# A new order of all four engines' steps in six local-attention layers

## The edit

TensorE's step begins with the value products of the tile before, the q projection, the weighting of the tile two back (now in two calls), and the k projection; then come four transposes of q and k with the per-sequence products between, and then scores and the transposes of the probabilities. The step of before had the k projection and the values, then transposes, both score groups, the weighting and the q projection of two tiles on. `project(0, ...)` moves from two tiles ahead to one, and the first feed-forward product leaves the ring for a `proj` bank. The per-sequence products change banks and lags.

VectorE starts its step with the norms, then reduces the scores; the sums and reciprocals of the softmax move behind them into the same step. GpSimd adds the second half of a tile's rotary products only after it has scaled the first, where before both additions came in the step ahead. For both q and k the squares now come before VectorE's products. ScalarE's loop follows the new order of what it empties and is left out below. In the diff lines removed from the step loops are left out, since the kernel above has them; in these loops a "+" line can be one that only moved.

```diff
-LAST_STEP = NT + 5
+LAST_STEP = NT + 6
 
 
 def ring_order():
 
     out = []
     for g in range(-1, LAST_STEP + 1):
-        mine = [(f"T{i}", g) for i in (2,)]
-        if g % TILES == 3:
-            mine += [("up", (g - 7) // TILES)]
-        mine += [("V0", g), ("V1", g), ("T3", g), ("P0", g - 1), ("P1", g - 1), ("O0", g - 1), ("O1", g - 1),
-                 ("T0", g + 1), ("T1", g + 1)]
-        out += [(name, k) for name, k in mine if 0 <= k < (NSEQ if name == "up" else NT)]
+        mine = [("V0", g - 1), ("V1", g - 1), ("O0", g - 2), ("O1", g - 2), ("T0", g), ("T1", g), ("T2", g), ("T3", g),
+                ("P0", g - 1), ("P1", g - 1)]
+        out += [(name, k) for name, k in mine if 0 <= k < NT]
...
-            def weigh(k):
-
-                pe.wait_ge(ring_free, RING["P1", k] + 1)
-                pe.wait_ge(moved, (k + 1) * 7 * 16)
+            def weigh(k, half):
+
+                if half == 0:
+                    begin("O0", k)
+                    begin("O1", k)
+                    pe.wait_ge(ring_free, RING["P1", k] + 1)
+                    pe.wait_ge(moved, (k + 1) * 7 * 16)
                 banks = [ring_bank(f"O{i}", k)[:, :].rearrange("p (q k) -> p q k", q=PAIRS) for i in range(2)]
                 pe.sem_inc(pe_passed, 1)
                 last = [None, None]
-                for p in range(PAIRS):
+                for p in range(4 * half, 4 * half + 4):
                     for odd in range(2):
                         for i in range(2):
                             for s in range(2):
...
                                     banks[i][64 * b:64 * b + 64, p, 32 * odd:32 * odd + 32],
                                     v[64 * s:64 * s + 64, :], pT[64 * s:64 * s + 64, p, 32 * w:32 * w + 32],
                                     start=True, stop=True)
-                for i in range(2):
-                    last[i].then_inc(ring_full, 1)
+                if half:
+                    for i in range(2):
+                        last[i].then_inc(ring_full, 1)
...
             for g in STEPS:
                 j = g % TILES
                 up, rest = seq_at(g, 7), seq_at(g, 8)
+                if rest is not None:
+                    proj_emptied(1, g)
+                    feed_up(proj_bank(1, 1), 1).then_inc(gelu_full, 1)
+                if tile(g - 1):
+                    values(g - 1, 0)
+                    values(g - 1, 1)
+                if tile(g + 1):
+                    if j == 0 and rest is not None:
+                        pe.wait_ge(gelu_done, 3 * rest + 1)
+                    if j == 0 and seq_at(g, 4) is not None:
+                        pe.wait_ge(attn_added, 2 * seq_at(g, 4) + 1)
+                    if j == 1 and seq_at(g, 9) is not None:
+                        pe.wait_ge(gated, 3 * seq_at(g, 9) + 2)
+                    if j == 2 and seq_at(g, 6) is not None:
+                        pe.wait_ge(attn_added, 2 * seq_at(g, 6) + 2)
+                    if j == 3 and up is not None:
+                        pe.wait_ge(var_read, up + 1)
+                    project(0, g + 1)
+                if rest is not None:
+                    pe.wait_ge(gelu_done, 3 * rest + 2)
+                    feed_up(proj_bank(1, 1), 3).then_inc(lin_full, 1)
+                    feed_up(proj_bank(1, 0), 2).then_inc(gelu_full, 1)
+                if seq_at(g, 10) is not None:
+                    feed_down(seq_at(g, 10), g)
+                if tile(g - 2):
+                    weigh(g - 2, 0)
+                    weigh(g - 2, 1)
+                if tile(g + 1):
+                    if rest is not None:
+                        pe.wait_ge(gelu_done, 3 * rest + 3)
+                        pe.wait_ge(gated, 3 * rest + 1)
+                    if j == 1 and seq_at(g, 9) is not None:
+                        pe.wait_ge(gated, 3 * seq_at(g, 9) + 3)
+                    if j == 2 and seq_at(g, 10) is not None:
+                        pe.wait_ge(ffn_read, seq_at(g, 10) + 1)
+                    project(1, g + 1)
+                if rest is not None:
+                    proj_emptied(0, g + 1)
+                    feed_up(proj_bank(0, 1), 4).then_inc(lin_full, 1)
+                if tile(g):
+                    transpose_qk(g, 0)
+                if seq_at(g, 6) is not None:
+                    mean(seq_at(g, 6), g)
+                if seq_at(g, 3) is not None:
+                    output(seq_at(g, 3), 0, g)
+                if tile(g):
+                    transpose_qk(g, 1)
+                if up is not None:
+                    spread(up, g)
                 if tile(g):
                     mask_scores(g)
+                if seq_at(g, 5) is not None:
+                    output(seq_at(g, 5), 1, g)
+                if tile(g):
                     transpose_qk(g, 2)
+                    transpose_qk(g, 3)
+                    score(g, 0)
+                if rest is not None:
+                    pe.wait_ge(gated, 3 * rest + 1)
+                    proj_emptied(1, g + 1)
+                    feed_up(proj_bank(1, 1), 5).then_inc(lin_full, 1)
+                if tile(g - 1):
+                    transpose_probs(g - 1, 0)
+                if seq_at(g, 6) is not None:
+                    variance(seq_at(g, 6), g)
                 if up is not None:
                     pe.wait_ge(w1_in, 16 * (up // BATCH + 1))
                     pe.wait_ge(h_done, up + 1)
+                    feed_up(proj_bank(0, 0), 0).then_inc(gelu_full, 1)
                 if tile(g - 1):
                     transpose_probs(g - 1, 1)
                 if tile(g):
                     score(g, 1)
 
...
             def squares_of(c, k):
 
-                if c:
-                    act.wait_ge(proj_full, 2 * k + 2)
-                else:
-                    act.wait_ge(turned_done, 2 * k + 1)
+                act.wait_ge(proj_full, 2 * k + c + 1)
                 need(act, ss_done, 2 * k + c - 1)
...
+            for t in range(-1, LAST_STEP + 1):
+                if seq_at(t, -1) is not None:
+                    stage_lo(seq_at(t, -1), 0)
+                if tile(t):
+                    add_halves(0, t)
+                if starts_layer(seq_at(t, -1)):
+                    make_rope(0, seq_at(t, -1))
+                if t % TILES == 2 and BATCH <= (t - 2) // TILES + BATCH < NSEQ:
+                    split_lo((t - 2) // TILES + BATCH, w_raw[:, :])
+                if tile(t):
+                    scale_heads(0, t)
+                    add_halves(1, t)
+                if starts_layer(seq_at(t, -1)):
+                    make_rope(1, seq_at(t, -1))
+                if seq_at(t, 0) is not None:
+                    stage_lo(seq_at(t, 0), 1)
+                if seq_at(t, 10) is not None:
+                    n = seq_at(t, 10)
+                    pool.wait_ge(ffn_read, n + 1)
+                    nc.gpsimd.tensor_tensor(resT[:, n % BATCH, :], xc[:, :], resT[:, n % BATCH, :], ALU.add).then_inc(res_done, 1)
+                    if n % BATCH == BATCH - 1 and n < NSEQ - 1:
+                        load_vec(n // BATCH + 1)
+                if tile(t):
+                    scale_heads(1, t)
+                if tile(t - 1):
+                    k = t - 1
                     pool.wait_ge(inv_done, k + 1)
                     pr = prob[k % 2][:, :, :, :]
                     nc.gpsimd.tensor_tensor(
                         pr, pr, rinv[:, :, :].rearrange("p q (s o) -> p q s o", o=1).broadcast_to([P, PAIRS, 2, KEYS]),
                         ALU.mult).then_inc(prob_done, 1)
...
-                if c:
-                    dve.wait_ge(sq_done, u + 1)
-                else:
-                    dve.wait_ge(proj_full, u + 1)
+                dve.wait_ge(sq_done, u + 1)
+                if c == 0:
...
-                if m is not None:
-                    nc.vector.tensor_copy(dev, rnorm[:, k % 2, 2 * HEADS:].rearrange("p (t o) -> p t o", o=1)
-                                          .broadcast_to([P, TILES, P])).then_inc(spread_done, 1)
+
+            def widen_deviation(k):
+                nc.vector.tensor_copy(dev, rnorm[:, k % 2, 2 * HEADS:].rearrange("p (t o) -> p t o", o=1)
+                                      .broadcast_to([P, TILES, P])).then_inc(spread_done, 1)
...
             for g in STEPS:
                 if tile(g + 1) or seq_at(g, 6) is not None:
                     norms_of(g + 1, seq_at(g, 6))
+                if seq_at(g, 8) is not None:
+                    gate(seq_at(g, 8), 1)
                 if tile(g):
                     dve.wait_ge(scr_full, g + 1)
                     nc.vector.tensor_reduce(rmax[:, :, :], scr[:, :, :, :], AX.X, ALU.max).then_inc(max_done, 1)
...
                         prob[g % 2][:, :, :, :].rearrange("p q s k -> p s q k"), scr[:, :, :, :],
                         rmax[:, :, :].rearrange("p s (q o) -> p s q o", o=1).broadcast_to([P, 2, PAIRS, KEYS]),
                         ALU.subtract).then_inc(sub_done, 1)
+                if seq_at(g, 7) is not None:
```

(129 more changed lines are left out.)

56 lines of the change are left out of this document (9 added, 47 removed).

## The computation

```python
for i in range(6):                                     # all in float32
    x = attn_layer(shift_tokens(x), Wqkv[i], q_scale[i], k_scale[i], Wo[i]) + x
    x = ffn_layer(shift_tokens(x), ln_g[i], ln_b[i], W1[i], b1[i], W2[i], b2[i]) + x

def attn_layer(x, Wqkv, qs, ksc, Wo):                  # 16 heads of 64, windows of 32 tokens
    q, k, v = split(x @ Wqkv)                          # 128 -> 3 x 1024
    q = rotate(l2norm(q) * qs); k = rotate(l2norm(k) * ksc)
    sim = q @ k.T * 8                                  # each window against itself and the one before
    return softmax(masked(sim)) @ v @ Wo

def ffn_layer(x, g, b, W1, b1, W2, b2):                # 128 -> 2 x 341 -> 128
    a, gate = split(layernorm(x, g, b) @ W1 + b1)
    return a * gelu(gate) @ W2 + b2
```

## The kernel as it stood

| | |
|---|---|
| median of the runs | 4195.8 us |
| the profiled execution | 4180.53 us, its span 4178.8 us |
| TensorE, matmuls | busy 3768.3 us (90%), 64802 instructions |
| TensorE, weight loads | busy 2825.4 us (68%) |
| VectorE | busy 3340.3 us (80%) |
| ScalarE | busy 2441.2 us (58%) |
| GpSimd | busy 2317.9 us (55%) |
| mean granted TensorE clock | 0.959 |

### Profiler output for the unedited kernel

The page is one execution under the profiler, slowest core; times in us unless marked ns, Lnnn a source line. Parts: engine busy times, 40 slices in busy tenths (PEclk is TensorE's granted clock), DMA queues, the critical chain, the costliest instruction groups (busy, mean ns, idle before and its releaser), DMA issues. The chain is left out here.

```text
span 4178.8 us, 148629 instructions
## 1 busy us (share of the span) xinstructions
PE 3768.3 (90%) x64802; PEld 2825.4 (68%) x64802; DVE 3340.3 (80%) x5087; ACT 2441.2 (58%) x4014; POOL 2317.9 (55%) x1367
## 2 busy tenths in 40 slices
PE   6888889589999999999999999899999999999996
PEld 4555555367777777777777777677777777777774
DVE  4445444388999988898998998889989999898983
ACT  3555555355666665656665665566666666566653
POOL 1001000366677666676666676667666677666661
PEclk8889998799999999999999999999999999999998
DMA  1000000121221211112221121111122111111112
GB/s 52 3 4 3 4 6 4 43 53 48 57 53 50 61 51 52 50 52 55 57 55 52 52 57 52 46 49 52 50 61 58 53 50 50 53 53 48 48 48 64
DMA packets 123003, 188.86 MB, mean 45 GB/s; under 512 B 25054, under 2 KB 44278, under 8 KB 122108
## 3 DMA queue, kind: packets, MB, share of 16 engines
q1 hardware_dynamic: 122364, 179.36, 15.9%
HBM read 24.08 MB, written 4.19 MB: 7 GB/s over the span
## 5 line engine op out<-in xcount | busy, mean ns | idle before, releaser
L1304 POOL TENSOR_TENSOR rc<-rc,rnorm 128x1024 f32<-128x1024 f32 x384 | 734.5, 1933 | 358.1 <-DVE rnorm L175 358.1
L1298 POOL TENSOR_TENSOR rc<-rc,rs 128x1024 f32<-128x1024 f32 x384 | 905.2, 2370 | 31.8 <-DVE rs L1366 28.0
L1326 POOL TENSOR_TENSOR prob_b<-prob_b,rinv 128x1024 f32<-128x1024 f32 x192 | 365.9, 1906 | 645.6 <-DVE rinv L1439 645.6
L1360 DVE TENSOR_TENSOR rc<-proj,rope_b 128x1024 f32<-128x1024 f32 x384 | 468.9, 1221 | 121.4 <-PE proj L906 73.2
L994 PE MATMUL ring<-pT,vmoved 64*64 64x32 f32 x18432 | 436.9, 221 | 106.8 <-issue 105.5
L1146 ACT ACTIVATE oT_b<-ring 128x512 f32<-128x512 f32 x384 | 209.3, 595 | 549.7 <-PE ring L994 549.7
L727 DVE TENSOR_REDUCE negmax<-tm 128x1 f32<-128x384 f32 (+3 forms) x512 | 247.7, 489 | 352.8 <-PE tm L419 343.6
L994 PEld LDWEIGHTS ring<-pT,vmoved 64*64 64x64 f32 x18432 | 401.9, 135 | 175.9 <-issue 158.2
L943 PEld LDWEIGHTS ring<-ident,rc 128*128 128x128 f32 x3072 | 361.2, 143 | 230.2 <-POOL rc L1304 72.6
L943 PE MATMUL ring<-ident,rc 128*128 128x128 f32 x3072 | 453.2, 277 | 59.0 <-POOL rc L1304 57.2
L1374 DVE TENSOR_REDUCE sums<-squares 128x16 f32<-128x1024 f32 x384 | 459.5, 1197 | 38.8 <-ACT squares L1158 38.0
(11 more groups left out here) (174 smaller groups left out, 8571.9 us busy)
## 6 DMA issues: line engine op xcount, KB each, us to landing
vmoved<-vown SPq DMA_DIRECT2D x576, 128.0 KB, 2.4
vmoved<-vown SPq DMA_DIRECT2D x192, 192.0 KB, 2.5
vmoved<-vown SPq DMA_DIRECT2D x576, 64.0 KB, 2.1
wqkv_raw<-in_L_ffn_Wqkv SPq DMA_DIRECT2D x40, 192.0 KB, 2.6
wo<-in_L_ffn_Wo SPq DMA_DIRECT2D x6, 512.0 KB, 4.4
x_attended<-xtok SPq DMA_DIRECT2D x8, 256.0 KB, 2.0
xtok_c<-x_attended SPq DMA_DIRECT2D x8, 256.0 KB, 4.5
out<-xtok_c SPq DMA_DIRECT2D x8, 256.0 KB, 2.5
```

Of the source, the lines that this page charges most:

```text
L1298: nc.gpsimd.tensor_tensor(rc[:, k % 2, c, :], rc[:, k % 2, c, :], rs[:, c, :], ALU.add).then_inc(add_done, 1)
L1304: nc.gpsimd.tensor_tensor(dst, dst, rnorm[:, k % 2, c * HEADS:(c + 1) * HEADS].rearrange("p (h o) -> p h o", o=1).broadcast_to([P, HEADS, ...
L1326: nc.gpsimd.tensor_tensor(pr, pr, rinv[:, :, :].rearrange("p q (s o) -> p q s o", o=1).broadcast_to([P, PAIRS, 2, KEYS]), ALU.mult).then_i ...
L1360: nc.vector.tensor_tensor(rc[:, k % 2, c, :].rearrange("p (h d) -> p h d", h=HEADS), proj[c][:, :].rearrange("p (h d) -> p h d", h=HEADS), ...
```

## On the chip

Change in run time: -6.7%.

The kernel after takes 3912.7 us (3909.73 to 3914.53), the kernel before beside it 4190.7 us: a ratio of 0.933 (95% interval 0.929 to 0.937), or 278 us less. The forecast was 4060 us with a range of 3960 to 4160, so the direction held and the size did not.

What follows compares the result with a forecast made beforehand. TensorE and VectorE both nearly full; with VectorE's clamp relieved, TensorE alone sets the pace. Two thirds of its 201 us idle time won gives 4196 - 135 = 4061 us, an extra drain step costing a few us; predicted 4060, range 3960 to 4160.

Steps and rivals of the forecast that it cites:

- TensorE's idle time is what there is to win: TensorE idle on issue before the weighting and for GpSimd's scaling before the q/k transposes: 201 us, or 1.05 us a tile.
- two thirds of 201 us: Share of TensorE's idle time expected to be won, as some issue time should stay or move: 4196 - 135 = 4061 us.
- three idle groups: TensorE's idle time: 105.5 and 38.1 us on issue before the weighting matmuls, 57.2 us for GpSimd's scaling before the q/k transposes.
- the row of some 200 small matmuls: Weighting right behind two score groups, each matmul with its weight load; in one tile a 0.64 us gap comes halfway through.
- wide products let it catch up: Twelve wide products ahead of the weighting and six behind it should let TensorE's instruction stream catch up.
- some issue time would stay: Part of TensorE's issue time before the weighting should stay or move to the score groups, so only two thirds is won.
- VectorE would be the limit but for its clamp: VectorE's clamp, 1.86 us for 32 columns, read as waiting for GpSimd's 2.37 us addition; relieved, TensorE alone sets the pace.
- its 1.7 us a tile: Most of this should go from VectorE's clamp, as GpSimd does its second addition only after the norms.
- The way to the slower side: GpSimd's scaling, addition, scaling before k's transposes, 1 us late in each of 192 tiles: about 4300 us; slower with 0.12.

## Looking back

### Why the prediction was right in its direction and too small

- **The main cause.** Of the 278 us that the change took off, about two thirds are time in which TensorE stood idle and no longer does, and the rest is busy time, which by an estimate below goes back for the most part to the same gaps. In a stretch of 2200 us TensorE waited 113 us for its own instructions before and 26 us after, and 29 us for GpSimd's scaling before and not at all after. TensorE takes its instructions in blocks of 256. A row of small matmuls, each with its weight load, uses a block up in 1.9 us (an estimate), and the next one is 2.2 to 3.0 us on its way; all 125 gaps of before lie at such a boundary. With wide products between the small ones the blocks used up in under 2.6 us went from 113 of 319 to 10 of 348.
- **That TensorE's idle time is what there is to win: right, but it was not all.** In both kernels TensorE's own ledger accounts for the time: 17.32 us a tile before and 15.94 after, of which idle 1.15 and 0.20.
- **The sum, two thirds of 201 us: this is the step that failed.** The forecast took 135 us off, to 4061 us where 3912.7 were measured, from three idle groups alone, and put TensorE's busy time at nothing without a reason. Over the whole span these groups fell by 161 us, from 201 to 40, which is four fifths and not two thirds. All other idle time of TensorE fell by 23 us, and its busy time by 87 us, from 3768 to 3681, with the same matmuls. These make the 271 us between the two spans.
- **What the busy time was.** In the stretch it fell by 0.43 us a tile. Before, the granted clock stood at 0.50, which is 1.2 GHz, for 75 us of the stretch, in 17 places, each soon after gaps; after, it did so once, for 3 us. Busy time times the missing share of the clock, summed over rows of 1 us, makes 35 us before and 2 us after, so the clock is worth about 0.26 us a tile (an estimate). The rest fits the way a gap is counted: the last matmul ahead of it adds its 0.22 us as busy, and TensorE stopped 161 times in 127 tiles before and 33 times in 138 after, which makes 0.23 us a tile; the two together are a little more than the 0.43 measured. The same estimate gives 16.08 us busy a tile for the old order with the q projection moved and GpSimd's second addition cut to an eighth, where 16.07 were measured, and is up to 0.3 us too high in the other edited kernels.
- **That the row of some 200 small matmuls outruns the instruction stream, and wide products let it catch up: right.** With the q projection alone moved ahead of the weighting in the old order, the gaps at the weighting fell from 93 to 5 us. The kernel took 4276 us all the same, beside 4187 for the kernel before: nothing stood any more between the weighting and the output product, and TensorE waited 50 us there for ScalarE to empty the banks. With GpSimd's second addition cut to an eighth as well it took 4183 us beside 4171, with 119 us of wait for ScalarE. With the weighting put back one tile, beside the scores, in the new order, it took 4268 us, 0.4 us a tile of it issue and 1.1 us new waits for other engines. No part tried by itself gained anything; the gain is that of an order in which all four engines fit. What the instruction gaps would be worth without the waits that each edit opened was not measured.
- **That some issue time would stay: right.** 26 us of 113 did.
- **That VectorE would be the limit but for its clamp: right for the new order, and the gain hangs on it; its 1.7 us a tile were 1.2.** The clamp gave 1.3 us, but the copy that widens the deviations took 0.3 us more a tile. With GpSimd's second addition alone put back ahead of the scaling, VectorE was busy for 2.0 us a tile more and the kernel took 4244 us, slower than before the change. In the old order the same wait was slack: with GpSimd's second addition cut to an eighth, and VectorE busy for 204 us less in the stretch, the kernel took 4192.8 us beside 4187.4.
- **The way to the slower side, GpSimd's longer chain in front of k's transposes: it did not come.** TensorE's idle time before these transposes, most of it for GpSimd's scaling, fell from 59 to 16 us over the span. The transposes now stand behind both projections and the weighting. The price of this way was also mis-added: 1 us in each of 192 tiles makes 4388 us and not 4300.

### What to carry to other kernels

When two engines are both about 90% busy, an experiment on one of them can show nothing or a loss and still name a true limit: test a suspected wait in the new order as well as in the old. Idle rows are a lower bound of what a starved TensorE loses: each gap hides 0.22 us more in the matmul ahead of it, and the clock can fall behind it. Where TensorE shows gaps on issue, count its instructions between them and compare their ends with the landings of the instruction transfers. Gaps a multiple of 256 apart, right behind a landing, are waits for instructions, and here wide products among the small ones took most of them away; other gaps on issue can be waits for an engine, as two groups of them were here. Before moving a GpSimd operation, look at which small VectorE instructions will run beside it, since they may take its whole length.

### What the runs showed that was not expected

- The wait for GpSimd moves from one small instruction to another: the copy that widens the deviations went from 0.43 us before to 1.68 us after, at the same size. With GpSimd's second addition put back ahead of the scaling, the first guess of the norms took 2.27 us beside it in one tile, and the product behind the first guess 2.31 us in another.
- The gaps on issue come with the instruction blocks. In the 2200 us of the kernel before, 125 of some 320 block boundaries stopped TensorE, for 0.9 us in the mean. The Trainium skill, "Runtime: NRT & Kernel Launch", section "Instruction fetch mechanics", says that instructions come in blocks of 16 KiB, 256 instructions, and that crossing one is mostly hidden. The trace agrees on the blocks; that the crossing is hidden held for about three in five boundaries before the change and for nine in ten after it, so the measurement decides here.
- A wait can hide under "issue". The 59 gaps in front of the output product in the old order with the q projection moved each end 0.10 us after ScalarE has emptied the weighting's banks, for which the program makes TensorE wait.
